# Rope halves exchanged by a transfer, and three pieces of a head pair's work reordered

## The diff under test

The two half-width sine products become one full-width product with a sine table whose halves are negated the other way round, written before the cosine product. Two SBUF-to-SBUF transfers on SyncE's queue (64 partitions x 512 float32, 128 KB each) then exchange the halves into `rope_swapped`, a free part of `wq_in`, and GpSimd adds that. SyncE's list is interleaved by pair: the filler stores of the first batch are spread over its four pairs, and the batch's loads and stores take fixed places between the exchanges. In VectorE's list the rotations are no longer split around other work. In ScalarE's list the high copies of the key and the first query stand behind later exponentials, and in TensorE's list the third projection is moved ahead of the values and the fourth unit of scores.

```diff
--- before.py
+++ after.py
@@ -135,6 +135,8 @@
         rope_c = sb("rope_c", [P, 2, T])
         rope_s = sb("rope_s", [P, 2, T])
         roped = sb("roped", [P, 2, T])
+
+        rope_swapped = wq_in[:, :, T:2 * T]
 
         kq = sb("kq", [P, 2, 3, 2, T], F32R)
         v_s = sb("v_split", [P, 2, NT, NKV * D], F32R)
@@ -187,6 +189,8 @@
         ring_free = sem("ring_free")
         xT_hi = sem("xT_hi")
         v_hi = sem("v_hi")
+        sin_ready = sem("sin_ready")
+        swapped = [sem("swapped0"), sem("swapped1")]
         rope_sum = sem("rope_sum")
         kq_hi = sem("kq_hi")
         kq_lo = sem("kq_lo")
@@ -243,25 +247,45 @@
             sp.dma_start(wo_in[:], wo.rearrange("(h p) n -> p h n", p=P)).then_inc(w_loaded[3], 16)
             sp.dma_start(router_w[:], router_wT.rearrange("(k p) e -> p k e", p=P)).then_inc(consts_loaded, 16)
 
+            def swap_halves(pair, j, parity):
+
+                n = pair * 3 + j
+                r = (parity * 3 + j) % 2
+                half = D // 2
+                sp.wait_ge(sin_ready, n + 1)
+                sp.dma_start(rope_swapped[0:half, r, :], rope_s[half:D, r, :]).then_inc(swapped[r], 16)
+                sp.dma_start(rope_swapped[half:D, r, :], rope_s[0:half, r, :]).then_inc(swapped[r], 16)
+
             def work(b, first, last):
-                if not last:
-
-                    sp.wait_ge(xn_ready, b + 1)
-                    sp.dma_start(x_in[:], rows_of(x_rows, b + 1)).then_inc(x_loaded, 16)
-                if not first:
-
-                    sp.wait_ge(x1_ready, b)
-                    sp.dma_start(rows_of(x1_rows, b - 1), yn[:]).then_inc(x1_stored, 16)
-                sp.dma_start(x_res[:], rows_of(x_rows, b)).then_inc(res_loaded, 16)
-                if first:
-
-                    sp.wait_ge(filler_ready, 1)
-                    for n in range(TILES):
-                        sp.dma_start(xs[n * P:(n + 1) * P, :], filler[:]).then_inc(xs_filled, 16)
-                if not first:
-                    sp.wait_ge(xn2_ready, b)
-                    sp.dma_start(rows_of(xn2_rows, b - 1), xn2_sb).then_inc(xn2_stored, 16)
-
+                for p in range(NP):
+                    def swap_next(j):
+                        if not (last and p == NP - 1):
+                            swap_halves(b * NP + p + 1, j, (p + 1) % 2)
+
+                    if p == 0 and not last:
+
+                        sp.wait_ge(xn_ready, b + 1)
+                        sp.dma_start(x_in[:], rows_of(x_rows, b + 1)).then_inc(x_loaded, 16)
+                    swap_next(0)
+                    swap_next(1)
+                    if p == 2 and not first:
+
+                        sp.wait_ge(x1_ready, b)
+                        sp.dma_start(rows_of(x1_rows, b - 1), yn[:]).then_inc(x1_stored, 16)
+                    if p == 2:
+                        sp.dma_start(x_res[:], rows_of(x_rows, b)).then_inc(res_loaded, 16)
+                    swap_next(2)
+                    if first:
+
+                        sp.wait_ge(filler_ready, 1)
+                        for n in range(p * TILES // NP, (p + 1) * TILES // NP):
+                            sp.dma_start(xs[n * P:(n + 1) * P, :], filler[:]).then_inc(xs_filled, 16)
+                    if p == 3 and not first:
+                        sp.wait_ge(xn2_ready, b)
+                        sp.dma_start(rows_of(xn2_rows, b - 1), xn2_sb).then_inc(xn2_stored, 16)
+
+            for j in range(3):
+                swap_halves(0, j, 0)
             batches(sp, work)
             sp.wait_ge(x1_ready, B)
             sp.dma_start(x1_rows[B - 1], yn[:]).then_inc(x1_stored, 16)
@@ -415,11 +439,11 @@
 
                     scores(b, p, 2)
                     transposes(b, p, 0)
+                    project(2)
                     if before:
                         values(pb, pp, 1)
 
                     scores(b, p, 3)
-                    project(2)
                     transposes(b, p, 1)
                     project_values(0)
                     if before:
@@ -573,13 +597,13 @@
                         ln_apply(b + 1, (0,))
                     if before:
                         oT_high(pb, pp, 0)
-                    kq_next(0)
                     if p == 2 and not last:
                         ln_apply(b + 1, (1,))
                     if p == 3 and not first:
                         x2_apply(b - 1, (0, 1))
                     normalise(b, p, 1)
                     exponentials(b, p, 2)
+                    kq_next(0)
                     if p == 3 and not first:
                         x2_apply(b - 1, (2, 3))
                     pT_high(b, p, 0)
@@ -587,7 +611,6 @@
                         y_apply(b - 1, (0, 1))
                     if before:
                         oT_high(pb, pp, 1)
-                    kq_next(1)
                     if p == 2 and not last:
                         ln_apply(b + 1, (2, 3))
                     if p == 1 and not first:
@@ -595,6 +618,7 @@
                     normalise(b, p, 2)
                     pT_high(b, p, 1)
                     exponentials(b, p, 3)
+                    kq_next(1)
                     normalise(b, p, 3)
                     v_next(0)
                     v_next(1)
@@ -662,7 +686,7 @@
                 dve.wait_ge(oT_hi, n + 1)
                 low_part(oT[:, LO, h, :], o_ps[:], oT[:, HI, h, :]).then_inc(oT_lo, 1)
 
-            def rotate_cos(pair, j, parity, unit, bank):
+            def rotate(pair, j, parity, unit, bank):
 
                 n = pair * 3 + j
                 r = (parity * 3 + j) % 2
@@ -670,20 +694,8 @@
                 dve.wait_ge(ring_full, unit + 1)
 
                 wait_if_any(dve, rope_sum, n - 1)
-                dve.tensor_tensor(rope_c[:, r, :], bank[:], tables[:, t, :], ALU.mult)
-
-            def rotate_sin(pair, j, parity, unit, bank):
-
-                r = (parity * 3 + j) % 2
-                t = 0 if j == 0 else 2
-                half = D // 2
-                dve.tensor_tensor(rope_s[0:half, r, :], bank[half:D], tables[0:half, t + 1, :], ALU.mult)
-                dve.tensor_tensor(rope_s[half:D, r, :], bank[0:half], tables[half:D, t + 1, :],
-                                  ALU.mult).then_inc(ring_free, 1)
-
-            def rotate(*which):
-                rotate_cos(*which)
-                rotate_sin(*which)
+                dve.tensor_tensor(rope_s[:, r, :], bank[:], tables[:, t + 1, :], ALU.mult).then_inc(sin_ready, 1)
+                dve.tensor_tensor(rope_c[:, r, :], bank[:], tables[:, t, :], ALU.mult).then_inc(ring_free, 1)
 
             def v_low(b, i):
                 dve.wait_ge(v_hi, b * NT + i + 1)
@@ -748,9 +760,9 @@
                     before = not (first and p == 0)
                     pb, pp = (b, p - 1) if p else (b - 1, NP - 1)
 
-                    def rotate_next(j, part=rotate):
+                    def rotate_next(j):
                         if more:
-                            part(b * NP + p + 1, j, (p + 1) % 2, *ring_unit(b, RING_ROPE[p] + j))
+                            rotate(b * NP + p + 1, j, (p + 1) % 2, *ring_unit(b, RING_ROPE[p] + j))
 
                     def v_next(i):
                         if p == 0:
@@ -759,34 +771,31 @@
                     row_max(b, p, 0)
                     if before:
                         pT_low(pb, pp, 3)
-                    rotate_next(0, rotate_cos)
+                    rotate_next(0)
                     row_max(b, p, 1)
                     inverse(b, p, 0)
                     if before:
                         pT_low(pb, pp, 4)
                     if p == 1 and not first:
                         y_statistics(b - 1)
-                    rotate_next(0, rotate_sin)
-                    rotate_next(1, rotate_cos)
                     inverse(b, p, 1)
                     if before:
                         oT_low(pb, pp, 0)
                     row_max(b, p, 2)
-                    rotate_next(1, rotate_sin)
+                    rotate_next(1)
                     if p == 0 and not last:
                         ln_statistics(b + 1)
                     if p == 2 and not first:
                         x2_statistics(b - 1, (0, 1))
                     inverse(b, p, 2)
                     pT_low(b, p, 0)
+                    rotate_next(2)
                     if before:
                         oT_low(pb, pp, 1)
                     row_max(b, p, 3)
                     if p == 2 and not first:
                         x2_statistics(b - 1, (2, 3))
-                    rotate_next(2, rotate_cos)
                     pT_low(b, p, 1)
-                    rotate_next(2, rotate_sin)
                     inverse(b, p, 3)
                     v_next(0)
                     v_next(1)
@@ -850,9 +859,11 @@
                 r = (parity * 3 + j) % 2
 
                 pool.wait_ge(ring_free, unit + 1)
+                pool.wait_ge(swapped[r], ((pair - parity) * 3 + (parity * 3 + j) // 2 * 2 + 2) * 16)
 
                 wait_if_any(pool, kq_lo, n - 1)
```

(5 more changed lines are left out.)

## What the kernel has to compute

```python
# x: (16, 512, 256); 8 query heads, 4 key/value heads, D = 128
h = layernorm(x)
q, k, v = heads(h @ Wq), heads(h @ Wk), heads(h @ Wv)
cos, sin = cos(emb), sin(emb)                  # emb = concat(freqs, freqs)
q = q * cos + rotate_half(q) * sin             # rotate_half(x) = concat(-x2, x1)
k = k * cos + rotate_half(k) * sin
attn = softmax(causal(q @ k.T / sqrt(D)))      # k, v repeated for 2 query heads each
x = x + layernorm((attn @ v) @ Wo)
x = x + layernorm(shared_ffn(layernorm(x)) + top2_of_8_experts(layernorm(x)))
```

## The kernel as it stood

| what | us |
|---|---|
| time, median of 3 runs (lowest to highest) | 2492.7 (2487.83 to 2494.94) |
| the profiled execution: its own time / its span | 2487.42 / 2485.7 |
| PE, DVE, ACT, POOL busy over the span | 2274.7, 1640.3, 1409.3, 953.0 |
| the same in the stretch 100 to 1200 us, all attention | 1041.82, 877.18, 790.47, 476.38 |

### Its profile

How to read it: one execution, slowest core, us unless ns; L and a number is a source line. 1 busy time by engine, 2 the same in 40 slices (tenths; PEclk the granted TensorE clock), 3 DMA queues, 4 the chain that set the end, 5 groups by cost and what they waited for, 6 DMA issues and landing times. The chain is left out here.

```text
span 2485.7 us, 46414 instructions
## 1 busy us (share of the span) xinstructions
PE 2274.7 (92%) x13826; PEld 1929.7 (78%) x13827; DVE 1640.3 (66%) x3713; ACT 1409.3 (57%) x3549; POOL 953.0 (38%) x953
## 2 busy tenths in 40 slices
PE   5999999999999999999999859699899999898997
PEld 4877877787887787788778747588788888787786
DVE  6877877777787778778777637433344444376766
ACT  4777777677677677767767633333255555332322
POOL 3444444344444434434443300666300000266663
PEclk9999999999999999999999979899999999899999
DMA  8300110010011001001000021644223333445452
GB/s 287 106 18 17 34 34 17 17 34 17 17 34 32 18 17 34 17 17 34 23 28 9 26 87 45 212 148 143 92 93 104 102 105 102 141 128 172 149 167 96
DMA packets 158372, 184.47 MB, mean 74 GB/s; under 512 B 14193, under 2 KB 143730, under 8 KB 158322
## 3 DMA queue, kind: packets, MB, share of 16 engines
q1 hardware_dynamic: 143730, 141.87, 17.9%
q0 software_dynamic: 14592, 41.96, 5.2%
HBM read 98.32 MB, written 85.46 MB: 74 GB/s over the span
## 5 line engine op out<-in xcount | busy, mean ns | idle before, releaser
L974 PE MATMUL sh_h_ps<-sh_xT,shared_w_split 128*128 128x512 f32 x1536 | 386.4, 403 | 6.1 <-DVE sh_xT L1032 5.9
L855 POOL TENSOR_TENSOR roped<-rope_c,rope_s 128x512 f32<-128x512 f32 x192 | 249.6, 1300 | 359.1 <-DVE rope_s L681 359.1
L860 POOL TENSOR_TENSOR kq<-roped,kq 128x512 fp32r<-128x512 f32 x192 | 247.7, 1290 | 309.9 <-ACT kq L467 309.9
L974 PEld LDWEIGHTS sh_h_ps<-sh_xT,shared_w_split 128*128 128x128 f32 x1536 | 290.8, 195 | 68.8 <-issue 5.9
L319 PE MATMUL s_ps<-kq 128*128 128x512 f32 (+3 forms) x1536 | 327.1, 336 | 9.1 <-POOL kq L860 9.1
L483 ACT ACTIVATE probs<-probs,row_inv 128x512 f32<-128x512 f32 (+3 forms) x512 | 267.3, 562 | 100.1 <-DVE row_inv L649 100.1
L635 DVE TENSOR_TENSOR pT<-t_ps,pT 128x512 fp32r<-128x512 f32 (+3 forms) x512 | 232.5, 485 | 127.2 <-ACT pT L467 125.3
L345 PE MATMUL o_ps<-pT,v_split 128*128 128x512 f32 (+3 forms) x1536 | 274.0, 328 | 22.7 <-DVE oT L635 20.2
L345 PEld LDWEIGHTS o_ps<-pT,v_split 128*128 128x128 f32 x1536 | 239.5, 190 | 70.5 <-DVE oT L635 24.4
L474 ACT ACTIVATE probs<-s_ps,neg_max 128x512 f32<-128x512 f32 (+3 forms) x512 | 267.4, 530 | 4.1 <-DVE neg_max L641 3.6
L467 ACT ACTIVATE pT<-t_ps 128x512 fp32r<-128x512 f32 (+3 forms) x512 | 202.2, 436 | 107.9 <-PE t_ps L331 106.3
(11 more groups left out here) (157 smaller groups left out, 3974.7 us busy)
## 6 DMA issues: line engine op xcount, KB each, us to landing
expert_rows<-filler SPq DMA_DIRECT2D x136, 128.0 KB, 1.9
e_x<-expert_rows SPq DMA_DIRECT2D x136, 128.0 KB, 2.0
expert_results<-e_y SPq DMA_DIRECT2D x136, 128.0 KB, 1.7
x_in<-_attn_hidden_states_dram SPq DMA_DIRECT2D x16, 512.0 KB, 4.3
x_res<-_attn_hidden_states_dram SPq DMA_DIRECT2D x16, 512.0 KB, 4.5
x<-yn SPq DMA_DIRECT2D x16, 512.0 KB, 3.2
xn<-wkv_in SPq DMA_DIRECT2D x16, 512.0 KB, 3.2
sh_x_in<-xn SPq DMA_DIRECT2D x16, 512.0 KB, 5.1
```

The source lines that it names most:

```text
L855: pool.tensor_tensor(roped[:, r, :], rope_c[:, r, :], rope_s[:, r, :], ALU.add).then_inc(rope_sum, 1)
L860: pool.tensor_tensor(kq[:, parity, j, LO, :], roped[:, r, :], kq[:, parity, j, HI, :].bitcast(F32), ALU.subtract).then_inc(kq_lo, 1)
L974: mm = pe.matmul(bank[:], w[:, a, k, m * P:(m + 1) * P], xT[:, c, k, :], start=(n == 0), stop=(n == 3 * KC - 1))
```

## Measured

New time over old: 0.9891, so faster.

| what | before | after |
|---|---|---|
| time, median of 4 runs, us | 2490.26 | 2463.39 (2459.27 to 2466.57) |
| ratio of the runs, 95% interval | | 0.9891 (0.9865 to 0.9917) |
| the profiled execution: its own time / its span | 2487.42 / 2485.7 | 2461.43 / 2459.8 |
| DVE busy over the span | 1640.3 | 1474.5 |

The account below looks back on a forecast made before the run. The prediction took TensorE to bound the attention phase. Half of 49 us of its waits, 24 us, came off 2492.7 us, giving 2468.7, about 2469 us, range 2442 to 2497.

Parts of the forecast that it names:

- TensorE is the bound, and VectorE's place in the chain sets its waits: Attention phase: TensorE busy 1041.82 of 1100 us, some 58 us idle; VectorE's program order decides when some inputs come.
- The three waits that the forecast named: TensorE waits on the rotation or the output's low part behind it: 20.9, 10.6 and 6.4 us in 1000 us.
- I expect half to be won: Attention: half of about 49 us of TensorE waits goes, 24 us; some waits pass to ScalarE, whose order also shifts.
- the 49 us: The three TensorE waits, 37.9 us in 1000 us, taken over the roughly 1300 us of attention.
- The transfers queue behind the filler stores, which may cost 5 us once: First batch: the transfers behind each sine product wait in the queue behind the filler stores, perhaps 5 us once.
- A transfer of 2 to 3 us "has room": Behind each sine product: third low part ended at 662.1 us, its scores loaded weights at 664.42; first two ready much earlier.
- The strongest way to a slower time: Transfers queued behind 512 KB loads and stores; ScalarE's copies hold scores, 0.5 us in 64 pairs, near 2525 us; slower 0.16.

## Afterwards

### Why the prediction was nearly right, by two errors that cancel

The forecast was 2469 us, in 2442 to 2497; measured were 2463.39. The main cause of the gain is the VectorE pass that is gone. With one full-width sine pass in place of the two half-width ones, everything else as before and the halves not exchanged, the kernel took 2426.5 us where the kernel before took 2489.7. The new order of the lists gives nothing by itself: with three passes kept and no transfer the kernel took 2560.2 us, and with the pass gone and no transfer it took 2428.7 us with the new lists, 2426.5 with the old.

- **TensorE is the bound, and VectorE's place in the chain sets its waits: right.** Over eleven steady batches TensorE was busy 910.35 of 961.73 us before and 897.78 of 922.28 after, so its idle time fell from 4.67 to 2.23 us per batch. The three waits that the forecast named (for the output's low part and for the rotation, 37.9 us in 1000) vanished.
- **"I expect half to be won", 24 us of 49: wrong.** The steady batches took 83.86 us instead of 87.43, and thirteen of them won 46.3 us. The halving had no row behind it. That the gain comes so near the 49 us is in part luck. The forecast took 37.9 us in 1000 from waits of the weight loads, times 1300 us of attention; but the last scores start at 1420 us. And the matmuls' own waits for the same releasers, in the kernel before, 200 to 1200 us, sum to 26.8:

```profile
PE o_ps L345 <- DVE oT L635: 14.9, 12, 1.2
...
PE ring L282 <- DVE rope_s L681: 8.0, 11, 0.7
PE ring L303 <- DVE rope_s L681: 3.9, 12, 0.3
```

All the matmuls' waits fell from 52.1 to 25.2 us in this stretch. A new one did come, 13.6 us for the last operand's low part (the kernel without transfers has it too, so it comes with the new lists), but others shrank with the three. The idle time gives 2.4 of the 3.56 us per batch; the other 1.1 are TensorE's busy time, whose ends are modelled, and no run says why it fell.
- **"The transfers queue behind the filler stores, which may cost 5 us once": the mechanism was right, the term was mis-sized.** It cost 24.6 us: the changed kernel comes to the end of its second batch 24.1 us later than the kernel before, and with those stores spread over all batches it took 2438.8 us. The forecast had no row for the 5 us. What holds the exchange is SyncE, which issues 34 stores in a row at about 0.5 us each, 18 us per block, while the finished sine product waits 8.2 us. It came at each pair boundary of the first batch and into the second, four waits of 4.7 to 9.1 us and not one. The forecast's sum left even the 5 us out. So some 22 us of gain and some 25 us of loss are missing from the sum, and it came out within 6 us. That is luck.
- **A transfer of 2 to 3 us "has room": right only because ScalarE's copies moved too.** It lands 2.3 us after its issue, and 3.06 us lie between the sine product and the sum. In the steady batches it costs nothing: 83.86 us per batch with it, 83.84 without. Outside them something remains: with the filler stores spread the kernel took 2438.8 us, without transfers 2428.7. But the room isn't where the forecast looked, between the third low part and the scores. It is in ScalarE's list, where a copy that waits holds all that stands behind it.
- **The strongest way to a slower time** was ScalarE's in-order copies waiting for late transfers, with the gain eaten and 0.5 us more in each of 64 pairs, near 2525 us. The danger is real, and the moved copies are what averts it: with the two copies back at their old places, all else as changed, the kernel took 2525.1 us. ScalarE then waited 77.0 us in 1000 for the sums instead of 16.1, and the batch took 87.49 us, as much as the 87.43 before the change: the gain is eaten. But the two times of 2525 us agree by luck. The loss beyond the gain is in the start: this kernel still has the blocks of 34 filler stores in the first batch and comes to the end of its second batch 36.1 us after the kernel before. The old places were not run with the stores spread.

The Trainium skill, page "DMA: Bandwidth & Descriptors", section "Rules for kernel authors", says to issue a transfer early, compute meanwhile and wait for it late, so that its fixed cost overlaps; the batch agrees, with 83.86 us where the copies come late and 87.49 where they come early. Its section "Issuing engines are not separate DMA queues" calls the sequencer's time to start a transfer "usually small relative to the DMA itself"; here it is 0.46 to 0.60 us beside a landing of 2.3 us, and in a row of 34 it decided the start.

Part of the slow start is TensorE's clock. Windows of the kernel after and then of the kernel before over the same 20 us (busy us of PE, PEld, DVE, ACT, POOL, granted clock, DMA share, GB/s):

```profile
140.00:160.00 20.00, 10.95 (x60) 9.68 (x59) 7.11 (x21) 6.40 (x15) 7.82 (x9) 0.74 0.40 120
```

```profile
140.00:160.00 20.00, 17.34 (x114) 14.58 (x113) 16.11 (x40) 13.63 (x38) 8.04 (x10) 1.00 0.00 1
```

Where TensorE had waited 9.1 us, its granted clock was 0.74 over the stretch, so part of it ran at the lower of the two levels, 1.2 GHz. Up to the end of the second batch TensorE was busy for 166.4 us in the changed kernel and 160.5 us with the stores spread, for the same work: 6 us of the 29 that separate the two there (220.4 and 191.4 us). When the last transposes of the block for the router start, at the end of the attention, 27.2 us of the 29 are left. The two profiled spans differ by 19.7 us (the medians by 24.6): the rest goes behind the attention, where the kernels have the same code and the profiled executions of all of them scatter by up to 11 us.

### What to carry to other kernels

An engine off the bound can still set the time through its order: price a pass that goes by the bound engine's waits that hang on it, and take off no share of them without a row that shows a new releaser. A transfer that replaces a pass is free only where the in-order engine behind it comes to its result late enough, so move the consumer's place together with it. And before a latency-bound transfer is put on a queue, look at what else that queue issues in one row, by issue time and not only by bytes.

### What the runs showed of the hardware

In the kernel before, a sine product over 64 partitions x 512 float32 took VectorE 693 and 684 ns on the mean, and the cosine product over 128 partitions x 512 took 686 ns: here the half-width passes were no shorter, so one pass in place of two is one pass saved.

In the attention of the kernel after, an issue of an exchange of 128 KB inside SBUF held SyncE's queue for 0.46 us (the first of two) and 0.60 us (the second) in most rows; in a block of 34 filler stores of the same size to memory the issue took 0.52 to 0.54 us on the mean. With the stores spread, two of them in a row took 1.08 us, where the DMA engines' share was 0.33 (60 to 110 us). 34 at that pace are 18.4 us, and the blocks of 34 took 17.6 to 18.4 us: the issues' own time accounts for it. An exchange landed 2.3 us after its issue, against 1.9 for a filler store.
